# Base products of the first graph network: out of the two projections, into the two attends

### What is the reference?

```python
h0 = gat_conv(inputs, src, dst, fc1_w, ...)          # 8 heads
h1 = relu(h0 + norm * (inputs @ wb0.T + bb0))        # base of layer 1
h2 = gat_conv(h1, src, dst, fc2_w, ...)              # 1 head
cat = concatenate([inputs, h1], axis=-1)
return h2 + norm * (cat @ wb1.T + bb1)               # base of layer 2
```

### What was edited?

`project` loses the base products and takes its tiles in pairs always; with `keep` it stores the transposed rows to DRAM. A new helper, `Beside`, runs in the first two attends: in every second group it multiplies one tile of transposed rows by the base weights, adds the bias by a matmul with a row of ones, and stores the result; it fetches the tile two ahead. In the second attend it takes both kept arrays, so that one base is stored instead of two and the second `combine` loads one. An attend with a helper has one PSUM buffer for the destination terms instead of two. The first turn and the last three of such an attend stand outside the loop.

```diff
-def project(c, name, K, h, w_t, w_nat, attn_dram, heads, table, base=None):
+def project(c, name, K, h, w_t, w_nat, attn_dram, heads, table, keep=None):
-    nb = base.n if base else 0
-    W = 1 if nb > D else 2
+    W = 2
...
                 def store(u, s, i):
                     nt = in_unit(u, W)
-                    for out, staged in ((table, stage), (base.out, bstage)) if nb else ((table, stage),):
-                        sp.wait_ge(s_out, (u + 1) * nout)
-                        sp.dma_start(out[at(u * W * P, nt * P), :].rearrange("(t p) n -> p t n", p=P), staged[:, s, 0:nt, :]) \
-                            .then_inc(s_store[s], 16)
+                    if keep is not None:
+                        sp.wait_ge(s_hTc, u + 1)
+                        sp.dma_start(keep[at(u * W, nt), :, :].rearrange("t p d -> p t d"), hT[:, s, 0:nt, :]).then_inc(s_keep[s], 16)
+                    sp.wait_ge(s_out, (u + 1) * nout)
+                    sp.dma_start(table[at(u * W * P, nt * P), :].rearrange("(t p) n -> p t n", p=P), stage[:, s, 0:nt, :]) \
+                        .then_inc(s_store[s], 16)
...
-                        if nb:
-                            for k in range(2):
-                                mm = pe.matmul(ps_b[s][:, n, :], turned[k], wb[:, k, :], start=(k == 0), stop=(k == 1 and bias is None))
-                            if bias is not None:
-                                mm = pe.matmul(ps_b[s][:, n, :], K.ones[0:1, :], bias[:], start=False, stop=True)
...
                     if not early(t):
                         act.wait_ge(s_mm, t - 1)
+                        if keep is not None:
+                            act.wait_ge(s_keep[s], turn_of(t, s, i) * 16)
...
-                    if nb:
-                        ins += [act.copy(bstage[:, s, 0:nt], ps_b[s][:, 0:nt])]
...
+        ps_terms = [c.ps(f"{name}pe{i}", [P, 512], ctx) for i in range(1 if side else 2)]
+        ps_e = [x[:, 0:G * 2 * heads].rearrange("p (g h) -> p g h", g=G) for x in (2 * ps_terms)[0:2]]
...
-                    if narrow_:
+                    if side:
                         if not below(g, 1):
                             pe.wait_ge(s_z, g)
                     elif not below(g, 2):
                         pe.wait_ge(s_z, g - 1)
...
+class Beside:
+    PEEL = 3
...
+    def fetch(self, sp, j, b):
+        for n, source in enumerate(self.turned):
+            sp.dma_start(self.hT[:, b, n].rearrange("p k m -> p (k m)"), source[at(j), :, :].rearrange("t p d -> p (t d)")).then_inc(self.s_in[b], 16)
...
+    def store(self, sp, i, r):
+        j, real = self.tile(i, r)
+        if r % 2 == 0 or not real:
+            return
+        b = r // 2
+        sp.wait_ge(self.s_out, j + 1)
+        sp.dma_start(self.out[at(j * P, P), :], self.stage[:, b]).then_inc(self.s_store[b], 16)
+        if not (isinstance(j, int) and j + 2 >= T):
+            self.fetch(sp, j + 2, b)
...
+    def tensor(self, pe, i, r, part):
+        j, real = self.tile(i, r)
+        if r % 2 or part or not real:
+            return
+        b, n = r // 2, len(self.turned)
...
+        pe.wait_ge(self.s_in[b], (i + 1) * 16 * n)
+        for m in range(n):
+            for k in range(2):
+                pe.matmul(self.ps[:, 0:D], self.hT[:, b, m, k, :], self.w[:, m, k, :], start=(m == 0 and k == 0), stop=False)
+        pe.matmul(self.ps[:, 0:D], self.K.ones[0:1, :], self.b[:], start=False, stop=True).then_inc(self.s_mm, 1)
+
+    def scalar(self, act, i, r):
+        j, real = self.tile(i, r)
+        if r % 2 == 0 or not real:
+            return
+        b = r // 2
+        act.wait_ge(self.s_mm, j + 1)
+        if not (isinstance(i, int) and i == 0):
+            act.wait_ge(self.s_store[b], i * 16)
+        act.copy(self.stage[:, b], self.ps[:, 0:D]).then_inc(self.s_out, 1)
...
         project(c, "a1_", K, H, a["L0_gnn_fc1_wT"], a["L0_gnn_fc1_w"], a["attn_a1"], 8,
-                table8, Base(a["w_base"], a["b_base"], base_a))
+                table8, keep=turned_x)
...
-        attend(c, "g1_", K, e1, table8, 8, D, K.er, acc)
-        combine(c, "c1_", K, acc, 8, H, a["L0_gnn_bias1"], (base_a[:, 0:D],), relu=True, degree=True)
+        attend(c, "g1_", K, e1, table8, 8, D, K.er, acc,
+               Beside(K, "s1_", (turned_x,), (a["w_base"][:, 0:D],), a["b_base"][:, 0:D], base_a))
+        combine(c, "c1_", K, acc, 8, H, a["L0_gnn_bias1"], (base_a,), relu=True, degree=True)
         project(c, "a2_", K, H, a["L0_gnn_fc2_wT"], a["L0_gnn_fc2_w"], a["attn_a2"], 1,
-                table1, Base(a["w_base2"], None, base_b))
+                table1, keep=turned_h)
...
-        attend(c, "g2_", K, e1, table1, 1, D, K.er, acc)
-        combine(c, "c2_", K, acc, 1, X, a["L0_gnn_bias2"], (base_a[:, D:2 * D], base_b), residual=True)
+        attend(c, "g2_", K, e1, table1, 1, D, K.er, acc,
+               Beside(K, "s2_", (turned_x, turned_h), (a["w_base"][:, D:2 * D], a["w_base2"]), a["b_base"][:, D:2 * D], base_b))
+        combine(c, "c2_", K, acc, 1, X, a["L0_gnn_bias2"], (base_b,), residual=True)
```

More of the change, by code:

```diff
@@ L81, in leave, with loop @@
         self.base, self.n = 0, before + turns * period
-def loop(eng, turns, body, *steps, peel=False):
+def loop(eng, turns, body, *steps, peel=0):
     before = [s.n for s in steps]
@@ L89, in loop @@
     periods = [s.n - b for s, b in zip(steps, before)]
-    end = turns - 1 if peel else turns
+    end = turns - peel
     if end > 1:
@@ L97, in loop, with turn_of @@
         s.leave(end, b, p)
-    if peel:
-        body(end)
+    for i in range(end, turns):
+        body(i)
+def turn_of(t, s, i):
+    return t // 2 if isinstance(t, int) else i + (1 - s)
 def early(t):
@@ L663, in _ @@
                 pe.transpose(ps_ids[0:Q, 0:P], tid[:], K.ident[:]).then_inc(s_turned, 1)
-class Base:
-    def __init__(self, weights, bias, out):
-        self.weights, self.bias, self.out, self.n = weights, bias, out, out.shape[1]
 def extremes(v, st, elm, elv, vm, done):
@@ L792, in project @@
     s_rows = sem("rows")
-    nout = 3 + (1 if one else 0) + (1 if base else 0)
+    s_keep = [sem("keep0"), sem("keep1")]
+    nout = 3 + (1 if one else 0)
     nf = D + 2 * heads
@@ L802, in project @@
         vm = sb("vm", [P, 2])
-        if nb:
-            wb, bstage = sb("wb", [P, 2, nb]), sb("bstage", [P, 2, W, nb])
-            bias = sb("bias", [1, nb]) if base.bias is not None else None
         ps_t = [c.ps(f"{name}pt{i}", [P, W, D], ctx) for i in range(2)]
         ps_f = [c.ps(f"{name}pf{i}", [P, W, 512], ctx) for i in range(2)]
-        ps_b = [c.ps(f"{name}pb{i}", [P, W, nb], ctx) for i in range(2)] if nb else None
-        nload = 16 * (3 + (1 if nb else 0) + (1 if nb and bias is not None else 0))
+        nload = 16 * 3
         with nc.Block() as block:
@@ L816, in _ @@
                 sp.dma_start(attn[:], attn_dram).then_inc(s_w, 16)
-                if nb:
-                    sp.dma_start(wb[:], base.weights.rearrange("(c p) n -> p c n", p=P)).then_inc(s_w, 16)
-                    if bias is not None:
-                        sp.dma_start(bias[:], base.bias).then_inc(s_w, 16)
-                per = 32 if nb else 16
                 def store(u, s, i):
                     nt = in_unit(u, W)
-                    for out, staged in ((table, stage), (base.out, bstage)) if nb else ((table, stage),):
-                        sp.wait_ge(s_out, (u + 1) * nout)
-                        sp.dma_start(out[at(u * W * P, nt * P), :].rearrange("(t p) n -> p t n", p=P), staged[:, s, 0:nt, :]) \
-                            .then_inc(s_store[s], 16)
+                    if keep is not None:
[4 more added lines that the diff above has]
+                        .then_inc(s_store[s], 16)
                 tiles(store, sp, U)
                 for s in range(2):
-                    sp.wait_ge(s_store[s], per * ((U + 1 - s) // 2))
+                    sp.wait_ge(s_store[s], 16 * ((U + 1 - s) // 2))
+                    if keep is not None:
+                        sp.wait_ge(s_keep[s], 16 * ((U + 1 - s) // 2))
             @block.gpsimd
@@ L925, in tile @@
                     if not early(t):
-                        act.wait_ge(s_store[s], i * (32 if nb else 16))
+                        act.wait_ge(s_store[s], i * 16)
                     nt = in_unit(t, W)
@@ L971, in attend @@
         ps_w = ps_weights[:, 0:G * heads].rearrange("p (g h) -> p g h", g=G)
+        ps_terms = [c.ps(f"{name}pe{i}", [P, 512], ctx) for i in range(1 if side else 2)]
+        ps_e = [x[:, 0:G * 2 * heads].rearrange("p (g h) -> p g h", g=G) for x in (2 * ps_terms)[0:2]]
         if narrow_:
-            ps_eo = [c.ps(f"{name}{x}", [P, 512], ctx) for x in ("pe", "po")]
-            ps_e = 2 * [ps_eo[0][:, 0:G * 2 * heads].rearrange("p (g h) -> p g h", g=G)]
-            ps_o = [ps_eo[1][:, k * 64:k * 64 + nr] for k in range(G)]
+            ps_sums = c.ps(name + "po", [P, 512], ctx)
+            ps_o = [ps_sums[:, k * 64:k * 64 + nr] for k in range(G)]
         else:
```

(66 more changed lines are left out.)

### What does the profiler show before the change?

The page is one execution under the profiler, slowest core; times in us unless marked ns, Lnnn a source line. Parts: engine busy times, 40 slices in busy tenths (PEclk is TensorE's granted clock), DMA queues, the critical chain, the costliest instruction groups (busy, mean ns, idle before and its releaser), DMA issues. The chain is left out here.

```text
span 7643.6 us, 112751 instructions
## 1 busy us (share of the span) xinstructions
PE 5653.7 (74%) x24534; PEld 4344.2 (57%) x24535; DVE 4609.5 (60%) x10456; ACT 2349.4 (31%) x7977; POOL 4326.1 (57%) x4558
## 2 busy tenths in 40 slices
PE   3777778487778824991787786777777389999992
PEld 1355555376666623661665565666665367777782
DVE  5178888836666673745577777466666445555556
ACT  4244444232222201221444443322222123223220
POOL 0077777337777702003577775477776077777770
PEclk9878887687777756995877777777777589999985
DMA  3244444344444422211444443444444032222245
GB/s 121 83 134 134 134 134 134 102 128 132 131 132 131 132 71 79 83 61 40 129 132 132 132 133 101 118 132 131 132 131 114 11 79 53 57 52 57 56 52 174
DMA packets 448833, 803.45 MB, mean 105 GB/s; under 512 B 98157, under 2 KB 255586, under 8 KB 447118
## 3 DMA queue, kind: packets, MB, share of 16 engines
q0 software_dynamic: 200032, 468.97, 24.8%
q1 hardware_dynamic: 223102, 307.15, 12.7%
q10 hardware_dynamic: 25536, 25.69, 1.0%
HBM read 699.15 MB, written 103.53 MB: 105 GB/s over the span
## 5 line engine op out<-in xcount | busy, mean ns | idle before, releaser
L1016 POOL DMA_INDIRECT g_ring<-table,g_idx x3328 | 3156.1, 948 | 1043.2 <-issue 992.1
L1099 PE MATMUL g_po<-g_ring,g_M 128*128 128x257 f32 (+3 forms) x8832 | 2744.1, 465 | 821.6 <-ACT g_M L1043 419.2
L1099 PEld LDWEIGHTS g_po<-g_ring,g_M 128*128 128x128 f32 x8832 | 1861.9, 242 | 1524.0 <-DVE acc L1130 550.3
L1130 DVE TENSOR_TENSOR acc<-acc,g_po 128x257 f32 (+2 forms) x3328 | 1414.3, 425 | 636.6 <-DVE acc L1130 408.8
L1016 POOL DMA_INDIRECT g_ring<-tab_s,g_idx x1088 | 1029.0, 946 | 352.7 <-issue 320.8
L1074 PEld LDWEIGHTS g_pe<-er,g_MT 128*128 128x128 f32 x6720 | 991.8, 230 | 219.8 <-issue 195.6
L1074 PE MATMUL g_pe<-er,g_MT 128*128 x6720 | 971.7, 280 | 92.1 <-issue 45.6
L1052 ACT ACTIVATE g_ring<-g_ring 128x32 f32<-128x32 f32 (+1 forms) x3328 | 772.9, 321 | 6.7
L1134 DVE TENSOR_TENSOR g_MT<-g_row,g_pc 128x1024 f32<-128x1024 bf16 x562 | 681.3, 1212 | 10.0 <-DMA g_row<-e1locals 5.6
L1150 DVE TENSOR_TENSOR g_z<-g_ring,g_pe 128x32 f32<-128x32 f32 (+2 forms) x552 | 102.6, 186 | 951.1 <-DMA g_ring<-table,g_idx 565.7
L1112 DVE TENSOR_TENSOR g_M<-g_pc,e1dst_cols 128x512 f32<-128x512 f32 x848 | 546.0, 686 | 5.3 <-ACT g_pc L1028 5.3
(11 more groups left out here) (369 smaller groups left out, 4736.9 us busy)
## 6 DMA issues: line engine op xcount, KB each, us to landing
g_row<-e1locals SPq DMA_DIRECT2D x424, 256.0 KB, 3.4
g_ring<-table,g_idx POOLq DMA_INDIRECT x3328, 2.8
g_row<-e2locals SPq DMA_DIRECT2D x138, 256.0 KB
m_y<-y_dram ACTq DMA_DIRECT2D x28, 896.0 KB, 10.8
y_dram<-v_ys SPq DMA_DIRECT2D x64, 384.0 KB
g_ring<-tab_s,g_idx POOLq DMA_INDIRECT x1088, 2.4
base_a<-a_bstage SPq DMA_DIRECT2D x49, 256.0 KB, 2.0
c_ld<-base_a SPq DMA_DIRECT2D x14, 896.0 KB, 5.3
```

The lines of the kernel that those rows point to most:

```text
L1016: pool.indirect_dma_start(out=ring[:, r, k, 0:width], out_offset=None, in_=table, in_offset=bass.IndirectOffsetOnAxis(ap=idx[:, r, k:k + 1 ...
L1099: pe.matmul(ps_o[k][:, 0:nr], M[:, r % MB, k, :], ring[:, r, k, 0:nr], start=True, stop=True).then_inc(s_main, 1)
L1130: v.tensor_tensor(a, a, ps_o[k][:, 0:nr], ALU.add).then_inc(s_add, 1)
```

### What were the times without the change?

| | us |
|---|---|
| time, median of 3 runs (lowest, highest) | 7631.26 (7630.23, 7635.19) |
| the profiled execution, time | 7645.33 |
| the profiled execution, span | 7643.6 |

### Did it help?

Slower: a run takes 0.63% more time than it did.

The changed kernel takes 7676.35 us (median of 4 runs, 7670.25 to 7686.14) against 7630.74 us before: ratio 1.0063, 95% interval 1.0048 to 1.0077. The forecast was 7497 us.

A forecast was written before the change was run, and what follows sets the result against it. TensorE and its evictions were to bind where work goes away, GpSimd where it is added. The sum -180 - 14 + 30 + 30 = -134 gave about 7497 us; no range, only a strongest contrary case of about 7705 us.

The forecast's parts named there:

- The savings: Base products out of the first network's two projections, up to 139 + 41 = 180 us less; base addition out of its last combine, 14 us.
- Storing the turned rows: Both projections: twice the bytes per unit of two tiles, 0.6 us a unit, 25 units each, 30 us more.
- The added matmuls: Products moved into the attends, three and five matmuls a tile at roughly 0.5 us: 75 and 125 us of TensorE.
- a higher clock: TensorE's clock in the two attends, 0.80 and 0.76, may rise with more work; no size in the sum.
- the charge of 20 and 10 us for the attends: 20 us more in the first attend, tighter on VectorE, terms and row load; 10 us more in the second.
- 2 us of a group: Both attends: TensorE's free time in a 10 us group of eight gathers paced by GpSimd; a tile comes once in two groups.
- The forecast's own way to the other side: One terms buffer and late row load cost 1 us more in each of 104 attend groups: +208 us, about 7705 us; no chance given.
- the single buffer: Attends: one PSUM buffer for destination terms instead of two, a reason for the first's 20 us and for 1 us more a group.

### Why was the prediction wrong?

**The main cause.** In each group VectorE needs a row load, the group's destination numbers. SyncE issues these loads in program order, and the change puts into that order, at every second group, a wait for the finished base tile, the tile's store and its fetches. Before the change a row lay ready 15.3 us before its use (median of the first attend). The wait for the tile takes 15 to 16 us of it, and the store and fetches, 1.1 us of issue in the first attend and 1.6 us in the second, make every second row late. A late row delays VectorE's additions, these delay TensorE's next sums, these delay ScalarE's copy of the next tile, and so SyncE's next row load: a loop that takes longer than the gathers. Two groups took 22.4 and 23.2 us on average in the two attends, against 20.5 us before. With the row load alone moved ahead of the wait and the store (called early below), all else as in the changed kernel, the program took 7459 us instead of 7676 us, and the attends fell from 1166 and 1206 us to 1079 and 1072 us, against 1064 us each before the change. The change itself would then have been 2.2% faster than the kernel before; the order of one queue made it 0.6% slower.

**The savings were right.** The forecast took 180 us off the projections and 14 us off the combine, by comparison with the later projections that have no base. The trace shows 142 + 41 = 183 us and 15 us.

**Storing the turned rows was charged 30 us and cost almost nothing.** The 25 units of the first projection went out in 53.6 us (first to last store), against 52.4 us for a later one that stores half as much; the transfers ran at 218 GB/s and TensorE was busy for 57 of 58 us. Without this charge the forecast would have been 30 us further off; that it helped is luck.

**The added matmuls were sized too small, and it hardly mattered.** The forecast counted 75 and 125 us of TensorE, with the mean of one record for one matmul. A float32 matmul leaves two records in this trace (196 for 49 tiles with two product matmuls each), and with the bias row the busy time is 110 us in the first attend and 162 us in the second. Yet with the row load early, the attends with all these matmuls were only 15 and 7.5 us longer than before. TensorE's other work became shorter: the busy time of the sums fell from 620.9 to 597.8 us in the first attend and from 620.0 to 581.2 us in the second, while the granted clock went from 0.79 to 0.82 and from 0.74 to 0.83. The forecast had named a higher clock as possible without counting it. That the clock is the whole reason is not shown: with the products also moved behind the destination terms, the sums of the first attend took 587.3 us at a clock of 0.79, as before the change.

**The step that failed is the charge of 20 and 10 us for the attends.** The forecast took the attends to stay paced by GpSimd's gathers, since TensorE's busy share left "2 us of a group" free, and charged 30 us in all for the row load behind the store, the one buffer for the destination terms and the matmuls ahead of them. It expected the second attend to swallow nearly all. The attends took 102 and 142 us more, the second the most. The late row load was not followed through the loop: busy time of single engines does not bound a loop that goes through four of them. With that load early the added time is 22 us, so the charge would have fitted the rest. The forecast's own way to the other side, 1 us more in each group of both attends or 7705 us, has the right size: the attends took 213 us more than charged, 1.02 us a group. Of its two reasons the late row load holds and the single buffer does not.

**The single buffer for the destination terms was innocent in the second attend.** With two buffers again there the time stayed at 7675 us. TensorE reaches the terms only after the previous group's sums, and the second half of these waits for additions that VectorE makes after its logits, so the condition that the one buffer adds is met by then. In the first attend it was not tried alone; with the one buffer left in and the row load early that attend is 15 us longer than before, which is the most that it could cost there once the row is in time.

**TensorE was not full, and the products' place mattered little.** With the product matmuls taken out and the late row load left in, 7611 us remained: the late load, with the bias row's matmuls, holds 169 us of the 243 us that the attends gained, all the added matmuls with the row load early 22 us, and the two together add some 52 us more. The split is rough, since the bias row is in both parts. With the products moved behind the destination terms and the row load late, the median was 7672 us. An account in which the late load and the matmuls simply add up against the time that the gathers leave free had put the run without products at 7440 to 7490 us; the 7611 us refute it. What fills the 52 us was not separated.

**Waiting or queueing.** With SyncE still waiting for the finished tile, but issuing the row load before the store and the fetches, the program took 7476 us and the attends 1081 and 1077 us. So with the wait in place it is the two or three transfers ahead of the row load (1.1 and 1.6 us from the store to the row load, medians of the two attends) that make nearly the whole loss. The wait alone costs little, but it is not harmless: it had used up the 15 us that the row had to spare, so that 1.1 to 1.6 us counted in full. Transfers without the wait were not tried; by the 15 us they would not have made a row late.

The Trainium skill, "DMA: Bandwidth & Descriptors", section "Rules for kernel authors", tells to issue a DMA early and to wait on its semaphore late. The traces agree: before the change VectorE waited 1.4 us for row loads in a whole attend, and 66 and 117 us when they were issued late. The same page, section "Issuing engines are not separate DMA queues", calls the sequencer's time to initiate a DMA usually small relative to the DMA itself; here 1.6 us of it, against the 4.2 us until the row could be used at one tile of the second attend, was enough to slow the program by some 200 us, since the wait ahead of it had put it on the loop.

### What carries over to other kernels?

When work is hung on a queue that already feeds a tight loop, write down for each transfer when it was issued before and when it can be issued now, waits included; put the loads that the loop needs ahead of the waits and stores that it does not need. A share of busy time, or a wait that another engine happened to end last, is not the slack of a loop: follow one round from engine to engine in the timeline. A helper that looks too costly for TensorE may be nearly free, so when one is slower than forecast, change its order in the queues first and take its work out last.

### What did the runs show of the hardware?

The same added work went with a higher granted TensorE clock in one place and a lower one in another. With the row load late, the clock of the second attend was 0.79 with the products and 0.73 without them, and that of the first 0.74 with them and 0.76 without. With the row load early it was 0.83 in the second and 0.82 in the first, against 0.74 and 0.79 before the change. Held up by the late load, TensorE had nearly as large a busy share in the first attend (953 of 1166 us, 0.82) as without the hold-up (896 of 1079 us, 0.83), but a clock of 0.74 and not 0.82. The two levels are 1.2 and 2.4 GHz, so these are means of time spent at either; what sets the share was not tried.

The row load of 256 KB took 3.4 us to land before the change, in the median of an attend, and 4.3 and 4.5 us in the two attends after it. With the row load early, the loads ahead of the store took 3.4 and 3.9 us in the two attends, and those right behind the fetches 4.1 and 4.3 us.
